# Attention block on Trainium2: the loads of matrices and weights and the position bias moved into the first V stage

## The chip, the cores and the metric

The kernel runs as one program on the 8 NeuronCores of one Trainium2 chip. Each core works on half of one of four images and needs nothing from the others. The metric is the device time in microseconds of the slowest core. Engines are named PE (TensorE), ACT (ScalarE), DVE (VectorE), POOL (GpSimd) and SP (SyncE); SP computes nothing here and only issues DMAs. SP and ACT each issue DMAs into a queue of their own, and both queues are served by the same 16 DMA engines of the core.

## The reference

```python
def layer(x):                       # x: (4, 96, 256, 256) float32
    # shifted-window attention plus a depthwise convolution of V
    n = ln_c(x)                                          # over the 96 channels of a pixel
    V = conv1x1(n, Wv, bv); QK = conv1x1(n, Wqk, bqk)
    qkv = roll(concat([QK, V]), (-4, -4))                # 8x8 windows, 3 heads of 32
    bias = relu(REL @ Wm1 + bm1) @ Wm2 + bm2             # (64, 64, 3): position bias
    a = softmax(q * SCALE @ k.T + bias + MASK) @ v
    conv = depthwise5x5(reflect_pad(V)) + bdw
    x = x + conv1x1(conv + roll(a, (4, 4)), Wp, bp)
    # quantised feed-forward, 96 -> 384 -> 96
    return x + q(relu(q(ln_t(x) @ W1 + b1)) @ W2 + b2)
```

## The kernel before

A core's half image is cut into 4 bands of 32 rows. Each band passes through three stages. In the **V stage** x comes in units of up to 4 blocks of 128 pixels; there are 22 units in the first band (`UNITS`). In the **convolution stage** PE multiplies V by the matrices `conv_own` (6 MB) and `conv_halo` (3 MB), after the borders of V have been copied inside the core by 56 DMAs (`copy_borders`). In the **attention stage** 16 steps (`UN`) run attention and the feed-forward, and the V stage of the next band runs beside them. So a V stage with nothing beside it exists once, at the start, and it is this first V stage and the setup around it that the change touches. Every engine has its program written out by hand; the engines meet only at counted semaphores.

For a unit u of the first V stage: SP loads it (`load_x`, into one of 4 buffers, so unit u waits until unit u-4 is normalised); DVE measures it (`measure`, L766 to L775), POOL takes the power -0.5 (L954), and DVE normalises two of its blocks (L781) and ACT the other two (`normal`, L638). The second half of this, `finish(u)`, is called inside the measurement of unit u+1, so unit u is normalised only once x of unit u+1 has landed. PE turns the blocks (`turn`, L366), ACT stores them (`store_x`), PE multiplies them by `wv_s` (`values`, L374), and ACT stores V in `v_own` (`store_values`). The program of PE puts `first_values(u - 2)` behind `first_turn(u)`.

Around that stands the setup. SP issues the small operands of the position bias (`in_rel`, `in_wm`, `in_bm`, `in_ones`), x of units 1 to 3, and then twelve weights and constants. ACT issues `conv_own` and `conv_halo` as eight DMAs. PE first computes the position bias: two matmuls of 225 columns (L394), then 24 of 3 columns (L400, L401), whose result ACT stores as `near_s`; after the turns of units 0 to 2 follow 16 matmuls with `pick_s` (L410). DVE builds rounded weights and the bias table behind unit 3 (`constants`, L819 to L842); it waits for eleven weights (`s_weights`) and for L410. POOL clears all of `v_own` (L956), `v_all` and `h16_all` before it begins; ACT stores nothing until that is done (`s_zeros`) and until the row of ones (`s_ones`) has come.

Of the kernel before, what the change touches and what calls it, by code (L numbers as in the profile page):

```python
# [6 lines left out]
ACT = mybir.ActivationFunctionType  # L7
# [4 lines left out]
B, C, H, W = 4, 96, 256, 256  # L12
HEADS, HD, WS, SS = 3, 32, 8, 4
# [10 lines left out]
WROWS = BAND // WS  # L24
# [9 lines left out]
UNITS, UNITS_WRAP = MAIN_UNITS + EDGE_UNITS, MAIN_WRAP + EDGE_UNITS  # L34
UNITS_CORE = PLAIN * UNITS + UNITS_WRAP
ROW = C * NB + 1
# [5 lines left out]
CHUNK = 24  # L42
XIN_RING, XN_RING, T_RING = 4, 3, 7
LAG = 2
STEPS = UN + LAG + 4
VH = HD + 1


def build(nc, xr, xw, wqk, wv, wva, wp, bdw, w1, b1, w2, b2, ident, own, halo, pick, rel, wm1, wm2, bm2, ones, masks,
          edges, out):  # L50
    ctx = ExitStack()
    with ctx:
# [246 lines left out]
        @block.sync  # L299
        def _(sp):  # L300
            for k in range(2):
                sp.sem_inc(s_st[k], 16 * UN // 2)

            def flat(t):
                return t.rearrange("p t c -> p (t c)")

            def load_x(band, u, beside):

                if u >= XIN_RING:
                    sp.wait_ge(s_xn, u + 1 - XIN_RING)  # L310
                    if not beside:
                        sp.wait_ge(s_xna, u + 1 - XIN_RING)
                sp.dma_start(flat(xin[u % XIN_RING]), xr[band * UNITS + u]).then_inc(s_xin[u % XIN_RING], 16)

            load_x(0, 0, False)
            sp.dma_start(ident_s[:], ident).then_inc(s_ident, 16)
            sp.dma_start(win[C:C + 1, :, :].rearrange("p b k -> p (b k)"), ones).then_inc(s_ones, 16)
            for dst, src in [(rel_s, rel), (wm1_s, wm1), (wm2_s, wm2), (bm2_s, bm2), (ones_s, ones[:, 0:128])]:
                sp.dma_start(dst, src).then_inc(s_positions, 16)
            for u in range(1, XIN_RING):  # L320
                load_x(0, u, False)
            loads = [(wv_s, wv), (pick_s, pick), (masks_s, masks), (w1_f, w1), (w2_f, w2), (b2_f, b2), (cols[:, 3:6], b1),
                     (wqk_s, wqk), (wva_s, wva), (wp_s, wp), (cols[0:C, 1:2], bdw), (cols[:, 12:16], edges)]
            for n, (dst, src) in enumerate(loads):
                sp.dma_start(dst if isinstance(dst, bass.AP) else dst[:], src).then_inc(s_wv if n == 0 else s_weights, 16)
            for u in range(XIN_RING, UNITS):
                load_x(0, u, False)
            sp.wait_ge(s_setup_done, 1)

            def body(band, wrap, nxt):  # L330
                sp.wait_ge(s_ve, units_of(wrap))
                copy_borders(sp, 0, wrap)
                sp.wait_ge(s_arrived, 4)
                sp.sem_clear(counted)
                sp.sem_clear(s_arrived)
                for e in s_go.values():
                    sp.sem_inc(e, 1)  # L337

                for u in range(0 if wrap else XIN_RING):
                    load_x(band + 1, u, True)  # L340
                for n in range(last_step(nxt)):
                    if n >= 2 and in_range(n + XIN_RING - 2, nxt):
                        load_x(band + 1, n + XIN_RING - 2, True)
                    load, store = chunks(n + 1)[0], chunks(n)[4]
                    if load is not None:
                        if load >= 2:
                            sp.wait_ge(s_t, load - 1)
                        if load >= T_RING:
                            done = load - T_RING
                            sp.wait_ge(s_st[done % 2], 16 * (done // 2 + 1))  # L350
                        sp.dma_start(flat(t_ring[load % T_RING]), xw[band * UN + load]).then_inc(s_xres[load % 2], 16)
                    if store is not None:
                        sp.wait_ge(s_ob, store + 1)
                        sp.dma_start(out[band * UN + store], flat(t_ring[store % T_RING])).then_inc(s_st[store % 2], 16)
            over_bands(sp, body)
            for k in range(2):
                sp.wait_ge(s_st[k], 16 * UN // 2)

        @block.tensor
        def _(pe):  # L360
# [17 lines left out]
            def first_turn(u):  # L378

                pe.wait_ge(s_xn, u + 1)  # L380
                pe.wait_ge(s_xna, u + 1)
                if u >= 2:
                    pe.wait_ge(s_xh, u - 1)
                turn(u, turn_bank(u))

            def first_values(u):

                if u >= 3:
                    pe.wait_ge(s_ve, u - 2)
                values(u, u % 3)  # L390

            pe.wait_ge(s_positions, 16 * 5)
            for k in range(2):
                mm(ps[:, k, 0:225], wm1_s[:, 128 * k:128 * k + 128], rel_s, start=True, stop=True).then_inc(s_hid, 1)  # L394
            for i in range(WS):
                o = ps[0:120, 2, 3 * i:3 * i + 3]
                for k in range(2):
                    if i == 0:
                        pe.wait_ge(s_hid_e, k + 1)
                    mm(o, hid[:, k, 15 * (7 - i):15 * (15 - i)], wm2_s[:, k, :], start=(k == 0), stop=False)  # L400
                last = mm(o, ones_s[:, 0:120], bm2_s, start=False, stop=True)  # L401
            last.then_inc(s_near, 1)
            pe.wait_ge(s_ident, 16)
            for u in range(3):
                first_turn(u)
            pe.wait_ge(s_near_e, 1)
            pe.wait_ge(s_weights, 16 * 11)
            for half in range(2):
                for j in range(WS):
                    last = mm(ps[64 * half:64 * half + 64, 3, 24 * j:24 * j + 24], pick_s[:, half, j, :], near_s,  # L410
                              start=True, stop=True)
            last.then_inc(s_bias, 1)
            pe.wait_ge(s_wv, 16)
            first_values(0)
            for u in range(3, UNITS):
                first_turn(u)
                first_values(u - 2)
            for u in range(UNITS - 2, UNITS):
                first_values(u)
            pe.wait_ge(s_setup_done, 1)  # L420
# [193 lines left out]
        def _(act):  # L614
            def copy(o, i, scale=1.0):
                return nc.scalar.activation(o, i, ACT.Copy, scale=scale)  # L616
# [25 lines left out]
            def store_values(u, bank, wrap=False):  # L642

                act.wait_ge(s_v, u + 1)
                edge, first, n = unit_of(u, wrap)

                def put(t, row, b, n):
                    return copy(view(v_own, PAD + ROW * row + b, 128, (NB, C), (1, n)),
                                ps[:, bank, C * t:C * (t + n)].rearrange("p (b c) -> p c b", b=n))
                if edge:  # L650
                    last = put(0, 0, first, n)
                    if not wrap:
                        last = put(0, WROWS + 1, first, n)
                else:
                    row, b = divmod(first, NB)
                    head = min(n, NB - b)
                    last = put(0, 1 + row, b, head)
                    if head < n:
                        last = put(head, 2 + row, 0, n - head)
                last.then_inc(s_ve, 1)  # L660

            for c in range(0, C, CHUNK):
                act.dma_start(conv_own[:, c:c + CHUNK, :], own[:, c:c + CHUNK, :]).then_inc(s_mats, 16)
            for c in range(0, C, CHUNK):
                act.dma_start(conv_halo[:, c:c + CHUNK, :], halo[:, c:c + CHUNK, :]).then_inc(s_mats, 16)
            for k in range(2):
                act.wait_ge(s_hid, k + 1)
                nc.scalar.activation(hid[:, k, :], ps[:, k, 0:225], ACT.Relu).then_inc(s_hid_e, 1)
            act.wait_ge(s_near, 1)
            copy(near_s, ps[0:120, 2, 0:24]).then_inc(s_near_e, 1)  # L670
            act.wait_ge(s_ones, 16)
            act.wait_ge(s_zeros, 1)
            for k in range(UNITS + 3):
                if k < UNITS:
                    normal(k, k + 1)
                if 2 <= k < UNITS + 2:
                    store_x(k - 2, turn_bank(k - 2))
                if k >= 3:
                    store_values(k - 3, (k - 3) % 3)

            def body(band, wrap, nxt):
                act.wait_ge(s_ve, units_of(wrap))
# [69 lines left out]
        def _(dve):  # L752
# [92 lines left out]

            for u in range(UNITS):
                unit(u)
                if u == 3:
                    constants()
                    dve.sem_inc(s_setup_done, 1)  # L850
            for tile in finish(UNITS - 1):
# [96 lines left out]
        def _(pool):  # L948
# [4 lines left out]
                pool.wait_ge(s_stat, count)  # L953
                gp.tensor_tensor(small[:, k, 2, lo:hi], small[:, k, 1, lo:hi], power[:, lo:hi], ALU.pow).then_inc(s_rl, 1)  # L954

            gp.memset(v_own[:], 0.0)  # L956
            gp.memset(v_all, 0.0)
            gp.memset(h16_all, 0.0).then_inc(s_zeros, 1)
            for u in range(UNITS):
# [213 lines left out]
```

## Time and profile before

| what | value |
|---|---|
| median of 3 runs | 994.83 us (994.0 to 997.38) |
| profiled execution, its own time | 1001.02 us |
| span of its slowest core, core 0 | 999.2 us |
| spans of the other cores | 982.7 to 990.3 us |
| first V stage on core 0, from start to the first border copy | 99.35 us |

The profiled execution lies 6.2 us above the median. A span counts from a core's first instruction to its last, and 1.8 us of the execution's own time lie outside it. The first V stage is a tenth of the span. All work behind it waits for its last V values, so a time at which it ends moves everything behind it.

### The profile page before, as it was taken

The numbers are of one execution on the slowest core, as the hardware profiler recorded it, in microseconds if no ns is written. First come the engines' busy times: TensorE is split into PE (matmuls) and PEld (weight loads), VectorE is DVE, ScalarE is ACT, GpSimd is POOL, SyncE is SP. The second block draws the span as 40 slices with busy tenths as digits, with TensorE's granted clock in tenths as the row PEclk, the third lists the DMA queues.
The fourth block names the chain that finished last, engine by engine and source line by source line (L and its number), as shares of the span: only waits on it lengthen the run. The fifth ranks groups of instructions, "written<-read, shape, count | busy, mean of one in ns | idle before, by whom it ended". The sixth has DMA issues, their size and how long they took to land. (4 is left out here: it accounts for less than half of the span.)

```text
span 999.2 us, 34774 instructions; the slowest of 8 cores (982.7 to 999.2 us)
## 1 busy us (share of the span) xinstructions
PE 823.3 (82%) x13965; PEld 635.9 (64%) x13965; DVE 691.1 (69%) x2417; ACT 594.7 (60%) x1220; POOL 586.0 (59%) x515
## 2 busy tenths in 40 slices
PE   0678888999976888999977988999977797789984
PEld 0566766677754766677755866677755585667762
DVE  0276168999975157999986167899977025478887
ACT  0158037889854046889864046889854103679984
POOL 4133025788885024788886025788887100479998
PEclk9999989999987879999996988999986687999996
DMA  9622611112112711122121611112113360001111
GB/s 270 190 80 65 137 50 42 51 57 73 59 63 64 118 49 50 34 73 68 55 65 57 134 53 41 45 62 74 54 61 95 53 113 23 18 18 53 54 50 55
DMA packets 45860, 70.63 MB, mean 71 GB/s; under 512 B 6976, under 2 KB 44552, under 8 KB 45184
## 3 DMA queue, kind: packets, MB, share of 16 engines
q1 hardware_dynamic: 39073, 51.82, 18.6%
q10 hardware_dynamic: 6624, 16.54, 6.3%
q8 instruction: 114, 1.87, 0.8%
q14 instruction: 49, 0.40, 0.1%
HBM read 41.55 MB, written 12.58 MB: 54 GB/s over the span
## 5 line engine op out<-in xcount | busy, mean ns | idle before, releaser
L616 ACT ACTIVATE kept<-ps 64x256 f32<-64x256 f32 (+3 forms) x384 | 188.0, 490 | 198.2 <-issue 117.9
L616 ACT ACTIVATE area<-ps 128x384 f32<-128x384 f32 (+4 forms) x449 | 221.1, 552 | 132.3 <-PE ps L606 50.6
L954 POOL TENSOR_TENSOR small<-small,power 128x4 f32<-128x4 f32 (+3 forms) x109 | 143.7, 1318 | 94.1 <-DVE small L775 91.3
L984 POOL TENSOR_TENSOR area<-area 128x768 f32<-128x768 f32 x64 | 94.1, 1470 | 89.7 <-DVE area L896 89.3
L781 DVE TENSOR_SCALAR area<-kept,meanvar,small 128x96 f32<-128x96 f32 x315 | 139.1, 496 | 0.3 <-issue 0.3
L860 DVE COPY v_own<-ps 128x476 f32<-128x476 f32 (+2 forms) x58 | 37.9, 657 | 135.3 <-PE ps L473 135.3
L374 PE MATMUL ps<-wv_s,win 97*64 97x96 f32 x1428 | 94.8, 282 | 32.9 <-ACT win L616 28.5
L939 DVE TENSOR_SCALAR area<-area,cols 128x512 f16<-128x512 f16 x192 | 111.6, 634 | 0.2
L1007 POOL CAST area<-area 128x1536 fp8e5<-128x1536 f16 x64 | 96.7, 1511 | 24.8 <-DVE area L939 24.7
L374 PEld LDWEIGHTS ps<-wv_s,win 97*64 97x64 f32 x1428 | 77.2, 159 | 52.2 <-issue 32.6
L889 DVE TENSOR_TENSOR area<-ps,table 128x384 f32<-128x384 f32 x144 | 66.1, 504 | 55.7 <-PE ps L441 53.4
L529 PEld LDWEIGHTS ps<-kept,area 128*64 128x64 f32 x1536 | 69.5, 145 | 43.1 <-issue 38.7
L766 DVE BATCH_NORM_STATS2 stats<-kept 128x6 f32<-128x96 f32 x357 | 65.3, 244 | 45.7 <-DMA kept<-in_xr 35.0
L529 PE MATMUL ps<-kept,area 128*64 128x66 f32 x1536 | 83.6, 238 | 10.4 <-ACT v_own L616 9.4
L429 PE MATMUL ps<-win,wqk_s 97*64 97x512 f32 x256 | 79.2, 696 | 11.0 <-issue 4.2
L975 POOL MEMSET area<- 1x512 f32 x4 | 2.1, 520 | 145.7 <-SPq L337 145.7
L991 POOL TENSOR_TENSOR area<-area,v_own 128x384 f32<-128x384 f32 x64 | 77.7, 1214 | 4.3 <-DVE area L918 4.1
L537 PE MATMUL ps<-area,w_s 96*128 96x512 f16 x192 | 75.5, 424 | 0.4 <-DVE area L889 0.4
L366 PE MATMUL ps<-ident_s,area 128*96 128x128 f32 x357 | 66.8, 318 | 8.7 <-ACT win L616 6.8
L473 PE MATMUL ps<-area,conv_halo 64*64 64x68 f32 (+1 forms) x1536 | 60.7, 231 | 15.4 <-DMA area<-v_own 15.3
L616 ACT ACTIVATE v_own<-ps 128x384 f32<-128x384 f32 (+3 forms) x120 | 55.7, 498 | 23.8 <-PE ps L374 23.8
L473 PEld LDWEIGHTS ps<-area,conv_halo 64*64 64x64 f32 x1536 | 54.1, 137 | 19.8 <-DMA area<-v_own 16.9
(73 smaller groups left out, 1587.8 us busy)
## 6 DMA issues: line engine op xcount, KB each, us to landing
kept<-in_xr SPq DMA_DIRECT2D x93, 192.0 KB, 2.5
area<-in_xw SPq DMA_DIRECT2D x64, 192.0 KB, 2.5
out<-area SPq DMA_DIRECT2D x64, 192.0 KB, 1.9
conv_own<-in_own ACTq DMA_DIRECT2D x4, 1536.0 KB, 17.7
area<-v_own SPq DMA_DIRECT2D x40, 102.0 KB
area<-v_own ACTq DMA_DIRECT2D x40, 102.0 KB
conv_halo<-in_halo ACTq DMA_DIRECT2D x4, 768.0 KB, 29.5
area<-v_own SPq DMA_DIRECT2D x60, 25.5 KB
```

Of the source, the lines that this page charges most:

```text
L374: last = mm(ps[64 * h:64 * h + 64, bank, C * t:C * t + C], normal_x(u, wrap)[:, t, 64 * h:64 * h + 64], wv_s[:], start=True, stop=True)
L429: q = mm(ps[64 * i:64 * i + 64, first, :], wqk_s[:, 64 * i:64 * i + 64], x, start=True, stop=True)
L473: last = mm(out_of(g, k, w), conv_halo[64 * w:64 * w + 64, c0 + k, :], view(area, NB * (c0 + k), 64, (ROW, rows), (1, NB), at=64 * w), sta ...
L529: last = mm(o, pt_s[:, 2 * h + a, 64 * b:64 * b + 64], v_s[back % 2][:, 2 * a + b, :, VH * h:VH * h + VH], start=True, stop=True)
L537: mm(ps[:, bank, :], w1_s[:, 128 * h:128 * h + 128], ht[c3 % 2], start=True, stop=True).then_inc(s_f1, 1)
L616: return nc.scalar.activation(o, i, ACT.Copy, scale=scale)
L781: return v.tensor_scalar(xn[u % XN_RING][:, t, 0:c], xin[u % XIN_RING][:, t, 0:c], meanvar[:, u % 3, 4 + t, 0:1], small[:, u % 3, 2, 4 + t ...
L939: last = v.tensor_scalar(y[:, j, :], y[:, j, :], cols[:, 9 + j:10 + j], 0.0, ALU.add, ALU.max)
L954: gp.tensor_tensor(small[:, k, 2, lo:hi], small[:, k, 1, lo:hi], power[:, lo:hi], ALU.pow).then_inc(s_rl, 1)
L984: gp.tensor_tensor(pp, pp, rowmax.unsqueeze(2).broadcast_to([128, 12, 64]), ALU.subtract).then_inc(s_sub, 1)
L991: gp.tensor_tensor(o_s, o_s, conv_tile(back), ALU.add).then_inc(s_oa, 1)
L1007: gp.tensor_copy(z8[c3 % 2], y16[c3 % 2], saturate=False).then_inc(s_z8, 1)
```

## The change

Nothing is computed otherwise; instructions change places. `POSITIONS_AT` is 7 and `MATRICES_AT` is 2.

```diff
@@ SP
             load_x(0, 0, False)
             sp.dma_start(ident_s[:], ident).then_inc(s_ident, 16)
+            load_x(0, 1, False)
             sp.dma_start(win[C:C + 1, :, :].rearrange("p b k -> p (b k)"), ones).then_inc(s_ones, 16)
+            sp.dma_start(wv_s[:], wv).then_inc(s_wv, 16)
+            for u in range(2, XIN_RING):
+                load_x(0, u, False)
             for dst, src in [(rel_s, rel), (wm1_s, wm1), (wm2_s, wm2), (bm2_s, bm2), (ones_s, ones[:, 0:128])]:
                 sp.dma_start(dst, src).then_inc(s_positions, 16)
-            for u in range(1, XIN_RING):
-                load_x(0, u, False)
-            loads = [(wv_s, wv), (pick_s, pick), (masks_s, masks), (w1_f, w1), (w2_f, w2), (b2_f, b2), (cols[:, 3:6], b1),
+            loads = [(pick_s, pick), (masks_s, masks), (w1_f, w1), (w2_f, w2), (b2_f, b2), (cols[:, 3:6], b1),
                      (wqk_s, wqk), (wva_s, wva), (wp_s, wp), (cols[0:C, 1:2], bdw), (cols[:, 12:16], edges)]
-            for n, (dst, src) in enumerate(loads):
-                sp.dma_start(dst if isinstance(dst, bass.AP) else dst[:], src).then_inc(s_wv if n == 0 else s_weights, 16)
             for u in range(XIN_RING, UNITS):
                 load_x(0, u, False)
+                for dst, src in loads[3 * (u - XIN_RING):3 * (u - XIN_RING) + 3]:
+                    sp.dma_start(dst if isinstance(dst, bass.AP) else dst[:], src).then_inc(s_weights, 16)
@@ PE
+            def positions():
+                pe.wait_ge(s_positions, 16 * 5)
...
+            def near():
...
+            def bias():
+                pe.wait_ge(s_near_e, 1)
+                pe.wait_ge(s_weights, 16 * 11)
...
             pe.wait_ge(s_ident, 16)
-            for u in range(3):
-                first_turn(u)
...
+            first_turn(0)
+            first_turn(1)
             pe.wait_ge(s_wv, 16)
-            first_values(0)
-            for u in range(3, UNITS):
+            for u in range(2, UNITS):
                 first_turn(u)
                 first_values(u - 2)
+                if u == POSITIONS_AT:
+                    positions()
+                if u == POSITIONS_AT + 1:
+                    near()
+                if u == POSITIONS_AT + 3:
+                    bias()
@@ ACT
-            for c in range(0, C, CHUNK):
-                act.dma_start(conv_own[:, c:c + CHUNK, :], own[:, c:c + CHUNK, :]).then_inc(s_mats, 16)
-            for c in range(0, C, CHUNK):
-                act.dma_start(conv_halo[:, c:c + CHUNK, :], halo[:, c:c + CHUNK, :]).then_inc(s_mats, 16)
...
+                if k == POSITIONS_AT:
+                    for part in range(2):
+                        act.wait_ge(s_hid, part + 1)
+                        nc.scalar.activation(hid[:, part, :], ps[:, 3 + part, 0:225], ACT.Relu).then_inc(s_hid_e, 1)
+                if k == POSITIONS_AT + 2:
+                    act.wait_ge(s_near, 1)
+                    copy(near_s, ps[0:120, 7, 0:24]).then_inc(s_near_e, 1)
+                if MATRICES_AT <= k < MATRICES_AT + C // CHUNK:
+                    c = CHUNK * (k - MATRICES_AT)
+                    act.dma_start(conv_own[:, c:c + CHUNK, :], own[:, c:c + CHUNK, :]).then_inc(s_mats, 16)
+                    act.dma_start(conv_halo[:, c:c + CHUNK, :], halo[:, c:c + CHUNK, :]).then_inc(s_mats, 16)
@@ DVE
-                if u == 3:
+                if u == POSITIONS_AT + 6:
                     constants()
@@ POOL
-            gp.memset(v_own[:], 0.0)
+            gp.memset(v_own[:, 0:PAD], 0.0)
+            gp.memset(view(v_own, PAD + ROW - 1, 128, (ROW, WROWS + 2)), 0.0)
+            gp.memset(v_own[:, PAD + (WROWS + 2) * ROW:], 0.0)
```

On the queue of SP the start of the program read as follows before; a row is an instruction with its line, what it writes and reads, and its shape as partitions x elements (`in_xr` is x, `in_wm` both `wm1` and `wm2`).

```order
L325 DMA wv_s<-in_wv 97x96
L325 DMA area<-in_pick 120x1024
L325 DMA area<-in_masks 128x192
L325 DMA area<-in_w 96x384
L325 DMA area<-in_w 128x288
L325 DMA area<-in_b 128x96
L325 DMA cols<-in_b 128x3
L325 DMA wqk_s<-in_wqk 97x192
L325 DMA wva_s<-in_wva 97x99
L325 DMA wp_s<-in_wp 97x96
L325 DMA cols<-in_bdw 96x1
L325 DMA cols<-in_edges 128x4
```

With the change the same place of SP's queue, from x of unit 5 on, reads:

```order
L314 DMA kept<-in_xr 128x384
L330 DMA area<-in_w 128x288
L330 DMA area<-in_b 128x96
L330 DMA cols<-in_b 128x3
L314 DMA kept<-in_xr 128x384
L330 DMA wqk_s<-in_wqk 97x192
L330 DMA wva_s<-in_wva 97x99
L330 DMA wp_s<-in_wp 97x96
L314 DMA kept<-in_xr 128x384
L330 DMA cols<-in_bdw 96x1
L330 DMA cols<-in_edges 128x4
L314 DMA kept<-in_xr 128x384 x14
```

The loads of `wqk`, `wva` and `wp` now stand between x of unit 6 and x of unit 7; before, all twelve stood between x of unit 3 and x of unit 4.

On ACT the change puts the matrix loads between the units (L655 normalises, L633 stores x or V):

```order
L633 ACTIVATE win<-ps 96x512
L697 DMA conv_own<-in_own 128x3072
L698 DMA conv_halo<-in_halo 128x1536
L655 ACTIVATE area<-kept,small 128x96 x2
L633 ACTIVATE win<-ps 96x512
L633 ACTIVATE v_own<-ps 128x96x4 x2
L697 DMA conv_own<-in_own 128x3072
L698 DMA conv_halo<-in_halo 128x1536
```

This is steps 2 and 3; steps 4 and 5 issue the third and fourth pair. Before, all eight stood at the head of ACT's program.

On PE the position bias stands after the change between units 7 and 11 (L369 turns, L377 multiplies by `wv_s`, L399 is the former L394, L408 and L409 the former L400 and L401, L418 the former L410):

```order
L399 MATMUL ps<-area 128x225 x2
L369 MATMUL ps<-ident_s,area 96x128 x4
L377 MATMUL ps<-wv_s,win 64x96 x8
L408 MATMUL ps<-area 120x3 x2
L409 MATMUL ps<-area 120x3
```

The last two rows are there eight times; then come the turns and values of two units, and L418. All of this stood ahead of the first values before.

## Rows read from the trace of the kernel before

**Rows 1.** Cores: span and granted clock of the slowest
```profile
core 0: 999.2 us, clock 0.910
```

**Rows 2.** Waits to 110 us, core 0: who waited for what, us, times, longest
```profile
DVE stats L766 <- DMA kept<-in_xr: 31.4, 8, 17.5
PE ps L394 <- DMA area<-in_ones: 27.8, 1, 27.8
DVE identh_s L819 <- DMA cols<-in_edges: 7.5, 1, 7.5
```

**Rows 3.** Timeline, the first issues on SP and ACT and the first memset
```profile
0.74 8.32 POOL L956 MEMSET v_own<- 128x9862 f32 x1 [0.29 <-POOLq L1157]
0.74 2.50 ACTq L663 DMA_DIRECT2D conv_own<-in_own  x4
0.88 0.41 SPq L313 DMA_DIRECT2D kept<-in_xr  x1
...
3.27 2.77 ACTq L665 DMA_DIRECT2D conv_halo<-in_halo  x4
```

**Rows 4.** Landing of x, 22 units, us from issue
```profile
DMA to landing us min/median/max: 2.2/2.4/32.0
```

**Rows 5.** DMA queues, 12 to 20 us (q10 ACT's, q1 SP's): packets, MB, share
```profile
q10 hardware_dynamic: 236, 2.54, 92.6%
q1 hardware_dynamic: 236, 0.11, 5.6%
```

**Rows 6.** Landing of the matrices: own, then halo (us from issue)
```profile
DMA to landing us min/median/max: 9.3/17.7/25.0
...
DMA to landing us min/median/max: 26.1/29.5/33.5
```

**Rows 7.** DMA queues, 42 to 49 us: packets, MB, rate, sizes
```profile
DMA packets 262, 0.15 MB, mean 21 GB/s; under 512 B 151, under 2 KB 261, under 8 KB 261
```

**Rows 8.** Timeline, 27 to 58 us: start, us, instruction, idle before
```profile
27.82 1.86 PE L394 MATMUL ps<-area 3*128 3x225 f32 x4 [27.82 <-DMA area<-in_ones]
29.61 1.08 PE L400 MATMUL ps<-area 128*120 128x3 f32 x4
40.88 0.19 ACT L616 ACTIVATE area<-ps 120x24 f32<-120x24 f32 x1 [10.80 <-PE ps L401]
51.12 0.23 DVE L819 CAST identh_s<-ident_s 128x128 f16<-128x128 f32 x1 [7.47 <-DMA cols<-in_edges]
51.23 2.86 PE L410 MATMUL ps<-area 120*64 120x24 f32 x29 [5.59 <-DMA cols<-in_edges]
55.16 0.90 DVE L842 TENSOR_TENSOR table<-table,area 128x192 f32<-128x192 f32 x3
56.83 0.82 ACT L638 ACTIVATE area<-kept,small 128x96 f32<-128x96 f32 x2 [12.39 <-DVE small L788]
```

**Rows 9.** Timeline of PE, 58 to 99 us: some turns and values
```profile
58.27 1.06 PE L366 MATMUL ps<-ident_s,area 128*96 128x128 f32 x4 [2.52 <-ACT win L616]
70.42 1.09 PE L366 MATMUL ps<-ident_s,area 128*96 128x128 f32 x4
76.44 1.55 PE L374 MATMUL ps<-wv_s,win 97*64 97x96 f32 x16
79.89 0.61 PE L366 MATMUL ps<-ident_s,area 128*96 128x128 f32 x4
80.43 0.88 PE L374 MATMUL ps<-wv_s,win 97*64 97x96 f32 x16
95.25 0.61 PE L366 MATMUL ps<-ident_s,area 128*96 128x128 f32 x4 [0.33 <-ACT win L616]
99.37 1.08 PE L429 MATMUL ps<-win,wqk_s 97*64 97x512 f32 x4 [0.63 <-ACT v_own L616]
```

**Rows 10.** Core 6, timeline of PE, 66 to 70 us
```profile
68.25 0.88 PE L374 MATMUL ps<-wv_s,win 97*64 97x96 f32 x16
```

**Rows 11.** One stretch, core 0: length, PE busy, PEld, DVE, ACT, POOL, granted clock
```profile
72.00:79.00 7.00, 7.00 (x60) 5.21 (x57) 5.03 (x36) 4.63 (x12) 2.95 (x4) 1.00 0.30 87
```

More of the change, by code:

```diff
@@ L44 @@
 LAG = 2
+POSITIONS_AT, MATRICES_AT = 7, 2
 STEPS = UN + LAG + 4
@@ L390, in first_values @@
                 values(u, u % 3)
[L392 to L396, printed above, removed]
-                for k in range(2):
[L398 to L401, printed above, removed]
@@ L402, in _ @@
-            last.then_inc(s_near, 1)
-            pe.wait_ge(s_ident, 16)
-            for u in range(3):
-                first_turn(u)
[L406 to L412, printed above, removed]
+            def positions():
+                pe.wait_ge(s_positions, 16 * 5)
+                for k in range(2):
+                    mm(ps[:, 3 + k, 0:225], wm1_s[:, 128 * k:128 * k + 128], rel_s, start=True, stop=True).then_inc(s_hid, 1)
@@ new lines, in near @@
+            def near():
+                for i in range(WS):
+                    o = ps[0:120, 7, 3 * i:3 * i + 3]
+                    for k in range(2):
+                        if i == 0:
+                            pe.wait_ge(s_hid_e, k + 1)
+                        mm(o, hid[:, k, 15 * (7 - i):15 * (15 - i)], wm2_s[:, k, :], start=(k == 0), stop=False)
+                    last = mm(o, ones_s[:, 0:120], bm2_s, start=False, stop=True)
+                last.then_inc(s_near, 1)
+            def bias():
+                pe.wait_ge(s_near_e, 1)
+                pe.wait_ge(s_weights, 16 * 11)
+                for half in range(2):
+                    for j in range(WS):
+                        last = mm(ps[64 * half:64 * half + 64, 3, 24 * j:24 * j + 24], pick_s[:, half, j, :], near_s,
+                                  start=True, stop=True)
+                last.then_inc(s_bias, 1)
@@ L660, in store_values @@
                 last.then_inc(s_ve, 1)
-            for c in range(0, C, CHUNK):
-                act.dma_start(conv_own[:, c:c + CHUNK, :], own[:, c:c + CHUNK, :]).then_inc(s_mats, 16)
-            for c in range(0, C, CHUNK):
-                act.dma_start(conv_halo[:, c:c + CHUNK, :], halo[:, c:c + CHUNK, :]).then_inc(s_mats, 16)
[L666 to L670, printed above, removed]
             act.wait_ge(s_ones, 16)
```

## The prediction

> **What bounds the kernel now.** I read the spans first [rows 1]: core 0 is the slowest, with 999.2 us, and the profiled execution took 1001.02 us. The change touches only what lies ahead of the first border copy, so I read the waits up to 110 us next [rows 2]. The reader is to see that two engines stand still there for want of DMAs: DVE waits 31.4 us for x, and PE waits 27.8 us for the last small operand of the position bias. The rows on the start say why [rows 3]: ACT issues all 9.4 MB of matrices from 0.74 us on, and SP's first load comes beside them. The timeline from 27 us [rows 8] then shows a serial setup: position matmuls from 27.82 us, `near` until 40.88, DVE's wait for the weights until 51.12, the table until 56.06, and at 56.83 ACT normalises its half of unit 3. The turn of unit 3 stands at 58.27 us [rows 9]. From there the V stage runs in a steady cycle and ends at 99.35 us. So the stretch up to 58 us, in which 3 units get done, is what could be won.
>
> **How the two queues share the engines.** In the rows of the queues [rows 5] SP and ACT moved the same number of packets in 8 us, 236 each, though ACT's are of 12 KB and SP's of 0.5 KB on average. That is one packet of one queue and then one of the other, whatever their sizes. It explains why x of unit 1 took nearly 30 us [rows 2, 4]: all of SP's packets ahead of it paid for one of ACT's each. ACT moved 2.54 MB in 8 us, 0.3175 MB per us, so 9.4 MB take 29.7 us; each engine carries 64 of its packets (8 loads of 128 rows over 16 engines). The landings agree [rows 6]: the last of them comes 33.5 us after its issue at some 5.3 us, at 38.8 us.
>
> **One DMA engine for 97 rows.** Between 42 and 49 us [rows 7] only `wqk`, `wva` and `wp` were under way, and 262 packets moved at 21 GB/s. The 16 engines together moved 2.65 MB in 8 us under load [rows 5], 331 GB/s or 20.7 each. So these three loads of 97 rows each run on one engine, at 7 us / 262 = 0.027 us a packet, 291 packets in 7.8 us. Before, they came when the matrices were done. In the changed order they stand in SP's queue between x of unit 6 and x of unit 7, and a sixteenth of x of unit 7 must pass the same engine behind them.
>
> **The change part by part.** The sum is made for core 0.
>
> *The start.* x of unit 0 lands at 0.88 + 2.4 = 3.3 us [rows 3, 4]. The memset of 8.32 us shrinks to slivers, and POOL is ready at about 3.3; nothing waits for it. Ahead of unit 2 the one engine carries the 42.5 KB of ones (2.1 us at 20.7 GB/s) and `wv` (97 x 0.027 = 2.6), so x of unit 2 lands at about 9.7 us and unit 3 soon behind. Units 0 to 2 are normalised by about 13.2 us, and with one store ACT issues the first matrix pair at about 13.8; I let it move from 15.8 on, two us behind its issue. The later pairs follow every 3 to 4 us, each needing 29.7 / 4 = 7.4 us to move, so ACT's queue stays filled until it has all moved. The issues cost ACT 2.50 + 2.77 = 5.3 us [rows 3], hidden in the starvation that comes next.
>
> *The new wait.* SP has issued x of unit 6 and the three 97-row loads at about 14 us. x of unit 6 gets through. On the one engine 64 packets of ACT then take turns with 64 of SP. That takes 29.7 us plus 64 small packets, 2 us: until 15.8 + 31.7 = 47.5 us. Of the 291 packets and the few ahead of unit 7 some 235 are left; 235 x 0.027 = 6.3 us, until 53.8. With its own packets and the landing, x of unit 7 is there at about 55.3 us. Unit 6 is normalised only in the measurement of unit 7, from about 56.5 us, and its turn comes 1.44 us behind ACT's part as at unit 3 (56.83 to 58.27 [rows 8, 9]), at 58.1 us. So before and after have a turn at the same time, of unit 3 before and of unit 6 after. Three units at the cycle there, 2.47 us (five units from 58.27 to 70.42, 12.15 / 5 = 2.43, and 2.5 behind it), are 7.4 us, with the 0.2 us **7.6 us won**.
>
> *The position bias on the path.* Before, it lay in the dead time. Now it stands in PE's program from unit 7 on, behind the starvation. L394 takes 1.8 us (27.82 to 29.61), `near` 11.3 (29.61 to 40.88), L410 2.9 [rows 8]. PE had no slack in this cycle: 7.00 us busy of 7.00 [rows 11]. ACT must wait in step 7 for L394 before it can normalise unit 8, and PE for that: two stores and a normalisation more, about 1.5 us. Together **17.5 us lost** at the slow level of the clock. `constants` takes DVE 5.0 us, from 51.12 to 56.06 [rows 8], of which the wait for L410 is a part. Before unit 13 DVE is ahead, since PE sits in `near`; behind the wait 2 us of table (from L410's end at 54.1 to 56.06) and a unit's measurement stand, which costs some **1.3 us**.
>
> *The clock.* The granted clock reads 1.00 throughout, yet 16 values matmuls take 1.55 us until 77 us and 0.88 from 79 us on [rows 9]: 1.2 and then 2.4 GHz. PE was last idle before 70.42, and with the rise the cycle falls from 2.47 to 1.7 us (79.89 to 95.25, nine units). The 11 us of three-column matmuls before did not raise it: what followed ran slow. By turns: unit 9's comes at 58.1 + 3 x 2.47 + 1.8 + 1.5 + 11.3 = 80.1 us. If the clock rises right there, three units before that of before (12), the gain is 3 x 0.77 = 2.3 us and half of L410, 1.45. **3.8 us won**; nothing, if the rise again comes as far behind PE's last idle time as it did.
>
> **The sum:** -7.6 + 17.5 + 1.3 - 3.8 = +7.4 us. The other way round: turn of unit 9 at 80.1, twelve cycles of 1.7 (20.4), 1.45, 1.3, and the 4.1 us from the last turn to the end (95.25 to 99.35 [rows 9]) make 107.4 us against 99.35, which is the same within the rounding of the cycles. The rest of the program is the same and moves as a whole. On the median, 994.83 + 7.4 = 1002.2 us; the profiled execution, 6.2 us above it, moves likewise, to 1008.4. Bounds of the likeliest case: +11.2 with the late rise of the clock, +3 with the landing of unit 7 some 3 us earlier and a part of `near` at the fast level; 998 to 1006.5.
>
> The Trainium skill ("DMA: Bandwidth & Descriptors", Queues, rings and completion order) has a DMA engine drain a whole packet, typically 9 to 17 descriptors of one queue, before it turns to the other. By that the three loads would need about 33 turns, not 291. Taken alone it would make the sum about -5, the second rival below; the equal counts of [rows 5], with loads of 24 and 512 bytes a row under way, speak for turns of one row.
>
> **The rivals.** *The clock rises before `near`.* On core 6 the values ran in 0.88 us already at 68.25 us [rows 10], and nine us of work lie between 58.1 and the start of `near` at 67.3. Then `near` costs 5.6, L410 1.45, and the 7.6 us are worth less: about +1 us, 996. Against it: core 0 needed until 79 us, and the slowest core sets the time. Chance 0.15.
>
> *SP's rows pass several at a time (faster).* If ten small rows go by for one of ACT's, 291 rows need 30 turns, about 15 us of ACT's packets, and 7.8 of their own: x of unit 7 lands at about 39 us. Units 8 and 9 then still take turns with the rest of the matrices until 48, so unit 8 is turned about 12 us before my forecast: 7.4 - 12 = -5 us, 990. From turns of about this length on the change wins. Against it stand the equal counts [rows 5]. Chance 0.13.
>
> *The three loads hold nothing up.* If the one engine gets through them by 25 us, only the pairing with the matrices slows x, and the whole position bias falls into that time: up to 20 us are won, 975. Only [rows 2] with its 31.4 us of waiting speaks for it; [rows 7] speaks against. Chance 0.07.
>
> **How the numbers follow.** Less than 0.3%, 3 us, can't be told from no change. My forecast has 0.65, the first rival 0.15, the second 0.13, the third 0.07. Slower: 0.65 less a little that lands under +3, plus a little of the first rival, 0.65. Same: 0.14. Faster: 0.21. The range from 986 to 1008 us holds the forecast, the first rival and most of the second, and leaves out the third and the far ends.
>
> **What the profile after would show.** Right: a gap on DVE in front of the measurement of unit 7, from about 20 us to about 55, ended by x; PE without a turn in the same gap; a DMA stretch of some 21 GB/s just before it ends; `near` at 67 us with 11 us; the first border copy at 107 us. Wrong: x of unit 7 on the spot or another unit starved, `near` in idle time, a clock that rises earlier, or a first border copy before 99 us.

## The result and the profile after

The changed kernel takes 1008.48 us in the median, the kernel before 994.41 in the same rounds. The ratio is 1.0131, with a 95% interval from 1.0104 to 1.0157: **slower by 1.3%, 13 us**. The medians given here and below are of all runs; the ratios leave out the slow ones, in which the cores of a die show a lower clock and take longer (one run of the changed kernel, with 1023.32 us), which is why the two medians differ by 14.1 us. The forecast was 1002.2, +7.4 us, in a range from 986 to 1008. The direction and most of the mechanism were right; one term of the sum, the clock, had the wrong sign, so that the time came out at the very end of the range (1.0131 times the 994.83 on which the forecast stood is 1007.9) and outside the 998 to 1006.5 of the likeliest case.

The profiled execution has its slowest core in core 6, with 1005.5 us. The waits up to 120 us answer to [rows 2] (who waited for what, us in total, times, longest):

```profile
core 6 of [0, 1, 2, 3, 4, 5, 6, 7], span 1005.5 us
engine line waited for: us in total, times, longest us
POOL small L973 <- DVE small L794: 79.3, 22, 20.5
DVE stats L785 <- DMA kept<-in_xr: 42.5, 8, 19.8
...
ACT area L633 <- PE ps L409: 10.5, 1, 10.5
```

DVE waits more for x than before, 42.5 us instead of 31.4, and its longest wait of 19.8 us is the starvation that the forecast describes. ACT now waits 10.5 us for `near` in the V stage. The timeline of the same core (start, length, instruction, idle before) shows the places one by one:

```profile
3.45 0.74 DVE L785 BATCH_NORM_STATS2 stats<-kept 128x6 f32<-128x96 f32 x4 [2.30 <-DMA kept<-in_xr]
...
32.25 0.74 DVE L785 BATCH_NORM_STATS2 stats<-kept 128x6 f32<-128x96 f32 x4 [12.98 <-DMA kept<-in_xr]
...
53.83 0.74 DVE L785 BATCH_NORM_STATS2 stats<-kept 128x6 f32<-128x96 f32 x4 [19.82 <-DMA kept<-in_xr]
...
56.19 1.06 PE L369 MATMUL ps<-ident_s,area 128*96 128x128 f32 x4 [18.71 <-ACT win L633]
...
60.65 1.87 PE L399 MATMUL ps<-area 3*128 3x225 f32 x4
64.25 1.06 PE L369 MATMUL ps<-ident_s,area 128*96 128x128 f32 x4 [1.73 <-ACT win L633]
65.23 1.55 PE L377 MATMUL ps<-wv_s,win 97*64 97x96 f32 x16
66.71 0.96 PE L408 MATMUL ps<-area 128*120 128x3 f32 x4
...
77.75 1.09 PE L369 MATMUL ps<-ident_s,area 128*96 128x128 f32 x4
...
82.61 3.16 PE L418 MATMUL ps<-area 120*64 120x24 f32 x32
...
98.12 0.64 PE L369 MATMUL ps<-ident_s,area 128*96 128x128 f32 x4
98.69 0.88 PE L377 MATMUL ps<-wv_s,win 97*64 97x96 f32 x16
...
106.83 0.61 PE L369 MATMUL ps<-ident_s,area 128*96 128x128 f32 x4 [0.35 <-ACT win L633]
...
110.95 1.08 PE L446 MATMUL ps<-win,wqk_s 97*64 97x512 f32 x4 [0.63 <-ACT v_own L633]
```

x of unit 0 is there at 3.45 us, x of unit 6 at 32.25, x of unit 7 at 53.83 (forecast 55.3). The turn of unit 6 comes at 56.19 (58.1). From 60.65 on the position bias stands on PE: `near` takes from 66.71 to 77.75, 11.0 us, and while it runs the other engines do next to nothing. Unit 9 is turned at 77.75 (80.1). Up to here the forecast holds within 2.4 us. Then the clock stays low: the turns follow every 2.50 us, with L418 once between them, to 98.12, where [rows 9] had the rise at unit 12; here it comes at unit 16.

The queues between 34 and 46 us, the counterpart of [rows 5] and [rows 7]:

```profile
DMA packets 520, 4.09 MB, mean 341 GB/s; under 512 B 52, under 2 KB 80, under 8 KB 298
## 3 DMA queue, kind: packets, MB, share of 16 engines
q10 hardware_dynamic: 492, 4.07, 95.9%
q1 hardware_dynamic: 28, 0.02, 1.5%
```

ACT's queue moved 492 packets over 16 engines; without the 52 of under 512 bytes they are 440 rows of 12 or 6 KB, 27.5 on each engine. SP's moved 28 in all, the rows of `wqk`, which alone was open on SP's side. On the one engine on which it lay, one packet of 768 bytes went by for each one of 12 or 6 KB. They went singly: in each single microsecond from 34 to 42 SP's queue moved 1 to 5 packets, never a group of ten. Equal counts alone, as in [rows 5], would also fit groups of ten on either side. SP itself stood meanwhile in the issue of `wva`:

```profile
15.54 23.38 SPq L330 DMA_DIRECT2D wva_s<-in_wva  x1
38.97 9.39 SPq L330 DMA_DIRECT2D wp_s<-in_wp  x1
48.46 2.30 SPq L314 DMA_DIRECT2D kept<-in_xr  x1
```

So x of unit 7 was not even issued before 48.46 us. The forecast had all three loads issued by about 14 us.

### The profile page after: what moved, and what is told of

The parts are those of the page before. It is cut to its first block and busy times, and to the rows that moved or that the text cites. A ratio compares the mean times of both kernels' runs of the same rounds, so it can differ in the third digit from the quotient of the medians.

```text
span 1005.5 us, 34776 instructions; the slowest of 8 cores (997.5 to 1005.5 us)
## 1 busy us (share of the span) xinstructions
PE 821.3 (82%) x13965; PEld 635.4 (63%) x13965; DVE 689.8 (69%) x2417; ACT 594.3 (59%) x1220; POOL 578.1 (58%) x517
## 3 DMA queue, kind: packets, MB, share of 16 engines
q1 hardware_dynamic: 39073, 51.82, 18.8%
## 5 line engine op out<-in xcount | busy, mean ns | idle before, releaser
L633 ACT ACTIVATE kept<-ps 64x256 f32<-64x256 f32 (+3 forms) x384 | 187.9, 489 | 200.0 <-issue 120.2
L633 ACT ACTIVATE area<-ps 128x384 f32<-128x384 f32 (+4 forms) x449 | 220.4, 553 | 127.8 <-PE ps L623 47.6
L973 POOL TENSOR_TENSOR small<-small,power 128x4 f32<-128x4 f32 (+3 forms) x109 | 143.6, 1317 | 113.1 <-DVE small L794 110.3
L800 DVE TENSOR_SCALAR area<-kept,meanvar,small 128x96 f32<-128x96 f32 x315 | 136.1, 486 | 0.3 <-issue 0.3
L377 PE MATMUL ps<-wv_s,win 97*64 97x96 f32 x1428 | 94.5, 283 | 34.9 <-ACT win L633 30.7
L377 PEld LDWEIGHTS ps<-wv_s,win 97*64 97x64 f32 x1428 | 76.9, 159 | 54.2 <-issue 34.7
L369 PE MATMUL ps<-ident_s,area 128*96 128x128 f32 x357 | 66.8, 317 | 50.4 <-ACT win L633 36.5
L369 PEld LDWEIGHTS ps<-ident_s,area 128*96 128x96 f32 x357 | 42.5, 145 | 59.8 <-DVE area L800 37.4
L633 ACT ACTIVATE v_own<-ps 128x384 f32<-128x384 f32 (+3 forms) x120 | 55.7, 498 | 27.2 <-PE ps L377 27.2
```

The source lines that it names most:

```text
L369: last = tp(ps[0:C, bank, 128 * t:128 * t + 128], xn[u % XN_RING][:, t, :], ident_s[:])
L377: last = mm(ps[64 * h:64 * h + 64, bank, C * t:C * t + C], normal_x(u, wrap)[:, t, 64 * h:64 * h + 64], wv_s[:], start=True, stop=True)
L800: return v.tensor_scalar(xn[u % XN_RING][:, t, 0:c], xin[u % XIN_RING][:, t, 0:c], meanvar[:, u % 3, 4 + t, 0:1], small[:, u % 3, 2, 4 + t ...
```

## The experiments

In all runs the time follows the end of the first V stage, within 3 us. The table gives, for each kernel, the mean over the 8 cores of the start of the first border copy (in some the first matmul behind it, within 0.1 us), when 16 values matmuls ran in 0.88 us on the cores, and the medians. On some cores the clock rose early as well and was low again at one of the next units; these rises stand in brackets. The kernel before took 994.8 us in the rounds of e1, e2, e3 and e5 and 995.6 in those of e4, e6, e7 and e8.

| kernel | V stage ends, us | clock rises, us | median, us | ratio to before (95%) |
|---|---|---|---|---|
| before | 97.4 | 68 to 79 | 994.4 | |
| changed | 111.5 | 84 to 101 (core 3 also at 19) | 1008.5 | 1.0131 (1.0104 to 1.0157) |
| e1_split | 104.4 | 75 to 97 (cores 4 and 6 also at 18 and 21) | 1003.0 | 1.0081 (1.0051 to 1.0111) |
| e2_bias_early | 92.7 | 65 to 78 | 991.5 | 0.9948 (0.9921 to 0.9975) |
| e3_constants_late | 113.0 | 84 to 100 (core 5 also at 20) | 1010.6 | 1.0153 (1.0127 to 1.0179) |
| e4_paddings | 98.4 | 71 to 86 | 995.8 | 0.9990 (0.9964 to 1.0017) |
| e5_best | 92.0 | 62 to 75 (cores 3 and 5 also at 43) | 988.3 | 0.9930 (0.9899 to 0.9961) |
| e6_near_out | 101.9 | 82 to 93, core 7 at 106 (core 0 also at 20) | 999.4 | 1.0043 (1.0017 to 1.0069) |
| e7_matrices_head | 110.7 | 85 to 98 (cores 5 and 7 also at 47) | 1007.8 | 1.0110 (1.0081 to 1.0139) |
| e8_one_queue | 81.0 | 21 to 76, low again in between on seven cores | 979.6 | 0.9817 (0.9766 to 0.9868) |

**The three loads of 97 rows, cut into 96 and 1.**

```diff
-                    sp.dma_start(dst if isinstance(dst, bass.AP) else dst[:], src).then_inc(s_weights, 16)
+                    dst = dst if isinstance(dst, bass.AP) else dst[:]
+                    if dst.shape[0] == C + 1:
+                        sp.dma_start(dst[C:C + 1], src[C:C + 1]).then_inc(s_weights, 16)
+                        dst, src = dst[0:C], src[0:C]
+                    sp.dma_start(dst, src).then_inc(s_weights, 16)
```

> The changed kernel, with each of the three loads of 97 rows cut into 96 rows and 1 row, at the same place of the queue. Theory A (the 97 rows run on one DMA engine and x of unit 7 stands behind them): the loads spread over 16 engines, six rows each; ahead of x of unit 7 stand some 60 packets per engine instead of 300 on one, nearly as many as the matrices have, so x of unit 7 lands near 45 us instead of 54, the V stage ends some 9 us earlier, at about 102 us, and the time is about 1000. Rival B (the matrices' bytes alone set when x of unit 7 lands, whatever row count the weights have): x of unit 7 lands near 54 as before, about 1008.

x of units 6 and 7 on core 0, and the queues between 34 and 46 us on core 1, the slowest:

```profile
33.31 0.74 DVE L789 BATCH_NORM_STATS2 stats<-kept 128x6 f32<-128x96 f32 x4 [14.33 <-DMA kept<-in_xr]
49.46 0.74 DVE L789 BATCH_NORM_STATS2 stats<-kept 128x6 f32<-128x96 f32 x4 [14.39 <-DMA kept<-in_xr]
```

```profile
q10 hardware_dynamic: 442, 3.75, 90.9%
q1 hardware_dynamic: 453, 0.27, 8.1%
```

x of unit 7 came at 49.46 us on core 0 and between 44.9 and 49.5 on the eight, instead of 53 to 57, and the two queues again moved equal numbers of packets, now 442 and 453 on all engines, where the uncut loads had 492 and 28. With the same bytes at the same place the V stage ends 7 us earlier, as theory A had it and B excludes. The gain of 7 us is less than the 9 expected, and the time is 1003.0 instead of about 1000. Part of that should be the small loads ahead of units 6 and 7: `b1` has 128 rows of 12 bytes, as many packets as x of a unit. No run takes them out.

**The position bias ahead of the starvation.**

```diff
-POSITIONS_AT, MATRICES_AT = 7, 2
+POSITIONS_AT, MATRICES_AT = 2, 2
```

> The changed kernel with POSITIONS_AT 2 instead of 7: the position matmuls stand at units 2 and 3 and L418 at unit 5, ahead of the starvation, constants behind unit 8. Theory A (the position bias costs its full length because it stands behind the starvation): 1.8 + 11 + 3 us of PE fall into idle time, and with the hand-offs the V stage ends 16 to 19 us earlier, at 92 to 95 us; time 990 to 993, a little faster than before. Rival B (PE had slack there and the loss has another cause): within 3 us of 1008.

Two rows of its slowest core, the first part of `near` and L418:

```profile
24.35 0.96 PE L408 MATMUL ps<-area 128*120 128x3 f32 x4
...
56.89 3.18 PE L418 MATMUL ps<-area 120*64 120x24 f32 x32 [16.48 <-DMA cols<-in_edges]
```

The V stage ends at 92.7 us, 18.8 earlier than with the change, and the time is 991.5, within what A expected. `near` runs from 24.35 to 35.4 us, in time in which PE waited in the changed kernel too (on core 6 from 22.0 to 34.9 us, for x of unit 6). The edit moves something else as well: in step 2 ACT first has to wait for L399 and store what it gives, so the first matrix pair goes out at 19.2 us instead of 13.6, and x of unit 6 is there by 21 us instead of 32. x of unit 7 hardly gains by it: on six cores it comes at 53.5 to 56.4 us as before, on cores 4 and 7 at 45.1 and 41.2. So the bias's place is the largest single part of the loss.

**Constants behind unit 20.** In the changed kernel the clock rose at 84 to 87 us on four cores, and on these PE then stood still for 1.8 us behind DVE's constants. Core 7 shows what followed:

```profile
88.53 0.88 PE L377 MATMUL ps<-wv_s,win 97*64 97x96 f32 x16
91.18 1.06 PE L369 MATMUL ps<-ident_s,area 128*96 128x128 f32 x4 [1.77 <-ACT win L633]
92.17 1.55 PE L377 MATMUL ps<-wv_s,win 97*64 97x96 f32 x16
...
101.72 0.88 PE L377 MATMUL ps<-wv_s,win 97*64 97x96 f32 x16
```

```diff
-                if u == POSITIONS_AT + 6:
+                if u == UNITS - 2:
```

> The changed kernel with constants behind unit 20 instead of unit 13. Theory A (on the cores where the clock rose at 84 to 87 us, DVE's constants let PE stand idle 1.8 us and the clock fell back for 12 us): no such fall, those cores end the V stage at about 107 us instead of 112; cores whose clock rose only after 95 us stay at 110 to 111, so the slowest of eight gains 0 to 3 us: 1005 to 1008. Rival B (constants cost their 5 us of DVE wherever they stand): all cores as before, 1008, with an idle stretch of PE near unit 20.

The time is 1010.6, no gain. On cores 1 and 2, whose clock rose at 84, there is no fall behind unit 13, and they end at 109.2 and 108.4, where the cores with the fall ended at 110.8 to 112.4. But the gap returned near the end, with 3.00 us on core 1:

```profile
98.23 0.88 PE L377 MATMUL ps<-wv_s,win 97*64 97x96 f32 x16
102.11 0.61 PE L369 MATMUL ps<-ident_s,area 128*96 128x128 f32 x4 [3.00 <-ACT win L633]
102.65 1.32 PE L377 MATMUL ps<-wv_s,win 97*64 97x96 f32 x16
103.91 1.09 PE L369 MATMUL ps<-ident_s,area 128*96 128x128 f32 x4
```

And on the six others the clock rose only at 87 to 100 us, so they end at 113 to 117. The time lies above what either theory gave. Behind unit 20 the constants cost every core a gap of 2.2 to 3.4 us. Behind unit 13 the four cores whose clock was still low had no gap, and the four others paid 1.8 us and the clock. For the slowest core neither place is better.

**Only the paddings cleared, in the kernel before.** The edit is the change's own three memsets.

> The kernel before, with only the memset changed: the paddings of V cleared instead of all of it. Both theories on the loads and the bias say nothing waits for that memset: POOL is ready at 3 us instead of 11, the V stage ends where it did, at about 97 us, time 994 to 995. Rival: the 8 us memset delays the first power on POOL and with it unit 0, and the start moves earlier by some us: then 990 or less.

995.8 us against 995.6, ratio 0.999: nothing waits for that memset, as the forecast had it.

**Most of `near` left out.**

```diff
-                for i in range(WS):
+                for i in range(1):
...
-                    copy(near_s, ps[0:120, 7, 0:24]).then_inc(s_near_e, 1)
+                    copy(near_s.rearrange("p (i h) -> p i h", h=HEADS),
+                         ps[0:120, 7, 0:3].unsqueeze(1).broadcast_to([120, WS, HEADS])).then_inc(s_near_e, 1)
```

> The changed kernel with 3 of the 24 three-column matmuls of near; the other seven eighths are left out, and the one result is copied eight times, so the position bias is not the reference's. Theory A (near costs its length, 9.7 us of 11, and besides keeps TensorE's clock low, so that it rises units later than before): the clock rises by about 80 us on nearly all cores, the V stage ends at 97 to 99 us, time 994 to 996. Rival B (near costs its length only, the clock rises by chance): the V stage ends at about 102 us, time about 999, and the rises scatter from 75 to 95 us.

999.4 us and a V stage that ends at 101.9: 9.6 us less, just the length left out. The clock rose at 82 to 93 us on seven cores, where A had about 80, and on core 7 only within the last 48 values matmuls. PE was through with `near` about 10 us earlier, but the rises are not 10 us earlier. So B holds, and `near` is not what kept the clock low. Core 7 is worth a look (start and end, length, then busy time with instructions of PE, weight loads, DVE, ACT and POOL, granted clock, DMA share and rate):

```profile
69.00:77.00 8.00, 8.00 (x72) 7.00 (x73) 3.16 (x21) 4.79 (x12) 2.11 (x2) 1.00 0.20 57
77.00:107.00 30.00, 29.92 (x256) 23.12 (x255) 15.70 (x108) 18.13 (x44) 8.21 (x8) 1.00 0.13 39
```

PE was busy for 37.92 of 38 us, and yet 16 values matmuls still took 1.55 us at 100.86, the 1.2 GHz level. Only the last 48 show the rise:

```profile
100.86 1.55 PE L377 MATMUL ps<-wv_s,win 97*64 97x96 f32 x16
103.36 3.62 PE L377 MATMUL ps<-wv_s,win 97*64 97x96 f32 x48
```

The 1.00 in the column of the granted clock does not speak against the low level. Ahead of a core's first change of level the column reads 1.00 even at the low level, here and in [rows 11]; behind it the column tells the two apart. Core 7 of the changed kernel, first at the high level and then back at 1.55 us:

```profile
85.00:90.00 5.00, 4.41 (x74) 3.70 (x70) 3.04 (x21) 2.60 (x7) 0.00 (x0) 1.00 0.28 82
92.00:100.00 8.00, 8.00 (x66) 6.03 (x66) 6.51 (x48) 5.36 (x15) 4.65 (x5) 0.50 0.32 89
```

**The matrices at the head of ACT again.**

```diff
+            for c in range(0, C, CHUNK):
+                act.dma_start(conv_own[:, c:c + CHUNK, :], own[:, c:c + CHUNK, :]).then_inc(s_mats, 16)
+            for c in range(0, C, CHUNK):
+                act.dma_start(conv_halo[:, c:c + CHUNK, :], halo[:, c:c + CHUNK, :]).then_inc(s_mats, 16)
             act.wait_ge(s_ones, 16)
```

(and out of the steps 2 to 5).

> The changed kernel with the matrices issued at the head of ACT's program again, as before the change; all else as changed. Theory A (whichever units the matrices meet, SP's rows take turns with 64 packets of ACT, and the three loads of 97 rows then cost their own 8 us): units 2 and 3 wait for wv behind the matrices until about 41 us, unit 7 lands near 60, the turn of unit 6 comes at about 61 us and the V stage ends 3 to 6 us later than with the change: time 1010 to 1014. Rival B (moving the matrices behind the first units is what made the kernel slower): back to 995 to 1000.

The turns of units 1, 5 and 6 on core 0:

```profile
40.63 1.06 PE L369 MATMUL ps<-ident_s,area 128*96 128x128 f32 x4 [12.79 <-ACT area L655]
...
50.10 1.06 PE L369 MATMUL ps<-ident_s,area 128*96 128x128 f32 x4 [0.44 <-ACT win L633]
...
56.85 1.06 PE L369 MATMUL ps<-ident_s,area 128*96 128x128 f32 x4 [4.20 <-ACT win L633]
```

1007.8 us, not to be told from the change's 1008.5. Most of the starvation has moved from unit 7 to the first units, and unit 6 is turned at 56.85, where the change has 56.19. I had expected 61, and a time of 1010 to 1014: x of unit 7 came at 54.5 us and not near 60. It came 8.4 us behind x of unit 6, so the three loads cost their full time, but PE had units to work on and stood still for only 4.2 us of it. B, by which the matrices' new place did the harm, falls clearly: within what can be measured that move neither costs nor wins anything in this kernel.

**Weights late, bias early, constants late.** This was meant as the better version.

```diff
+WEIGHTS_AT, BIAS_AT = 14, 18
...
-                for dst, src in loads[3 * (u - XIN_RING):3 * (u - XIN_RING) + 3]:
+                for dst, src in (loads[3 * (u - WEIGHTS_AT):3 * (u - WEIGHTS_AT) + 3] if u >= WEIGHTS_AT else []):
```

with `POSITIONS_AT` 2, the cut loads of e1, L418 at unit 18 and constants at unit 20.

> The changed kernel with the position bias at units 2 and 3, all weights behind x of units 14 to 17 with the 97-row loads cut into 96 and 1, L418 at unit 18, constants behind unit 20. Theory A (packets of SP and ACT take turns one by one, so what counts is how many rows of SP stand ahead of x): during the matrices, about 16 to 47 us, a unit of x costs 8 turns, 4 us, so unit 13 is there at about 48 us, then 2.5 us a unit; the V stage ends at 75 to 82 us against 97 before, time 974 to 980. Rival B (the matrices hold x up by their bytes, and x stands still until they have landed): units 7 on from 45 us, the V stage ends at about 90, time about 987.

988.3 us is faster than both kernels, but the V stage ends at 92.0, 10 us later than A and 2 us later than B. The numbers are B's, its mechanism is not: x of units 7 and 8 came at 32.1 and 37.3 us, while the matrices were under way, and not from 45 on. What A had missed: x of unit 13 is measured near 60 us instead of 48, and the likely reason is ACT's order. The store of `near` now stands in ACT's step 4, ahead of two of the four matrix pairs, and holds them up until 35.48 and 37.35 us (20.12 and 33.60 in the changed kernel); the first pair goes out at 19.42 instead of 13.58. No run tests that alone. On core 0:

```profile
35.37 0.45 PE L374 MATMUL ps<-ident_s,area 128*96 128x128 f32 x1
...
49.91 1.06 PE L374 MATMUL ps<-ident_s,area 128*96 128x128 f32 x4 [4.67 <-ACT win L638]
55.15 1.06 PE L374 MATMUL ps<-ident_s,area 128*96 128x128 f32 x4 [2.70 <-ACT win L638]
58.92 1.06 PE L374 MATMUL ps<-ident_s,area 128*96 128x128 f32 x4 [1.23 <-ACT win L638]
...
83.20 0.84 PE L374 MATMUL ps<-ident_s,area 128*96 128x128 f32 x4 [3.15 <-ACT win L638]
```

Units 8 to 10 still come only every 4 to 5 us, at 50 to 59 us, and the constants at unit 20 cost a gap of 3.15 us and the fast clock.

**Everything on one queue.** SP issues the matrices itself, 6 channels at a time, each pair behind a unit of x; ACT issues none.

```diff
+PIECE = 6
...
+                if MATRICES_AT <= u < MATRICES_AT + C // PIECE:
+                    c = PIECE * (u - MATRICES_AT)
+                    sp.dma_start(conv_own[:, c:c + PIECE, :], own[:, c:c + PIECE, :]).then_inc(s_mats, 16)
+                    sp.dma_start(conv_halo[:, c:c + PIECE, :], halo[:, c:c + PIECE, :]).then_inc(s_mats, 16)
@@ PE
+            positions()
+            near()
             pe.wait_ge(s_ident, 16)
```

with `MATRICES_AT` 5, the cut loads of e1, L418 at unit 9 and constants at unit 11.

> The changed kernel with the matrices on SP's queue in 16 pieces of 6 channels, each behind a unit of x from unit 5 on; the 97-row loads cut into 96 and 1; the position bias up to near ahead of unit 0, its operands right behind x of unit 0; L418 at unit 9, constants at unit 11. Theory A (one queue keeps its order, so x of a unit waits for one piece of the matrices, under 2 us, and nothing starves): the turn of unit 0 comes at 17 to 19 us, then 2.5 us a unit; with L418 and constants the V stage ends at 72 to 78 us, time 969 to 976. Rival B (the matrices' bytes hold x up in any order): a stretch of waiting for x of 10 us or more, the V stage ends after 85, time over 982.

979.6 us, **1.8% under the kernel before** (0.9766 to 0.9868) and 29 us under the changed one. The kernel differs from the changed one in five things at once (the queue, the size of the pieces, the cut loads, the place of the bias, that of the constants), so the run does not say what the single queue is worth alone. The V stage ends at 81.0, 16.4 us earlier than before, 3 to 9 us later than A gave. On core 0:

```profile
DVE stats L787 <- DMA kept<-in_xr: 24.8, 16, 4.8
...
PE ps L408 <- DMA area<-in_ones: 5.8, 1, 5.8
```

No wait for x is longer than 4.8 us, where it was 19.8. That there are still sixteen of them, 24.8 us in all, is the part that A had not. I put it down to the weights at units 5 and 6 and the pieces together, which would ask more of the DMA engines there than a unit's time holds; no run separates them.

## Why the prediction was right, and where it was wrong

*The start and the two queues: right in what decided.* x of unit 0 came at 3.4 us, ACT's first matrix issue at 13.63 (13.8), and SP's rows took turns with ACT's one for one: 28 on the one engine against 27.5. The Trainium skill ("DMA: Bandwidth & Descriptors", Queues, rings and completion order) lets an engine drain typically 9 to 17 descriptors of one queue before it switches. The trace disagrees here, with 1 to 5 packets of SP in each microsecond. The prediction's -5 for that rule took a turn of ACT's to be one row all the same; with turns of ten on both sides the shares, and with them the time, would hardly be others than with turns of one. The second rival, in which ten of SP's rows go by for one of ACT's, falls with the 28 against 27.5, and the third with x of unit 7 at 53.8 us.

*"x of unit 6 gets through": wrong, at no cost to the sum.* It came at 32.25 us, behind a wait of 12.98, since the three small loads ahead of it had to take turns as well. The prediction had itself named another starved unit as a sign of being wrong. ACT's fourth pair went out at 33.5 instead of about 23. SP was to have issued the three loads by 14 us, but stood in them until 48.46. As x of unit 7 was later still, nothing of the sum hung on either.

*The 97 rows on one engine: right.* x of unit 7 came at 53.8 us on cores 0 and 6 (52.96 to 56.69 on the eight), forecast 55.3; e1_split shows that the row count did it. In the sum: unit 6 turned at 56.2 instead of 58.1, so 9.5 us won instead of 7.6.

*The position bias: right.* Unit 6 to unit 9 took 21.6 us (56.19 to 77.75), forecast 22.0. The forecast's start of `near`, 67.3 us, leaves out the 1.5 us of ACT's work that its turn of unit 9 at 80.1 counts; the sum is not touched. e2_bias_early gives 18.8 us back, e6_near_out 9.6 for `near` alone.

*The clock: the term that failed.* I had 3.8 us won, "if the clock rises right there", at unit 9. It rose at unit 16 on cores 0 and 6, four units later than before the change, so that it cost time where it was to win some. From the turn of unit 9 to that of unit 21 it took 29.1 us (77.75 to 106.83), where the forecast had 20.4 + 1.45 + 1.3 = 23.2: 5.9 us more. The 1.3 us for `constants` were not paid on these cores, whose turns kept to 2.50 us behind L418, so the clock's part of the miss is 7.2. On the four cores on which it rose at 84 to 87 us it fell back after an idle time of 1.8 us behind the constants, so that they gained nothing either. The place of the rise was taken from one core of one execution.

*The base: too late by 2 us.* I summed on core 0, whose V stage ended at 99.35, the latest of the eight; the cores' mean was 97.4, since their clocks had risen up to 10 us sooner. With the change the mean is 111.5 (109.2 to 113.1).

Clock, base and the early units account for the miss. Core 0's end was reckoned by its times at 107.4, 8.0 behind 99.35. Unit 9 came 2.3 us earlier than reckoned, and the stretch behind it took 5.9 more, which makes 111.0 and is what core 0 and core 6 show. That is 13.6 us behind the mean of before, and the mean of the eight cores moved by 14.1; the time moved by 13. That the profiled execution came out at 1007.33 us, close to the 1008.4 forecast for it, is luck: the one of before lay 6.2 us above its median, the one after lies below its own.

*The first rival*, a clock that rises ahead of `near` and makes it cheap, happened on no core of this execution. On core 3 the clock rose at 19 us, but was low again at 36.3, and its `near` took 11 us too.

What stays open is what makes the clock rise. The runs rule out two answers: the thin matmuls of `near` (e6_near_out, 21 of 24 left out) and waits of PE alone (core 7 there, over 36 us without one at the low level). Rises at 18 to 47 us, on some cores of the changed kernel and of e1, e3 and e5 to e8, show that it also can come early. No run here shows what decides it.

## What to carry to other kernels

When two queues share the DMA engines, count packets, not bytes: here a row of 768 bytes beside the matrices waited for a row of 6 or 12 KB each time. A load of 97 rows put them all on one engine, and cut into 96 and 1 it no longer did; look for such a load ahead of one that is waited for, and cut off the odd row or move it. And before serial setup work is moved out of dead time, look for dead time that remains: the same matmuls cost 17 us behind the starvation, and their place ahead of it gave 18.8 us back.

## What the runs showed of the hardware that was not expected

SP stood 23.4 us in the issue of one load of 97 rows and 9.4 in that of the next, so a DMA that is slow on one engine also held up the issue of everything behind it. TensorE stayed at its 1.2 GHz level through more than 36 us without idle time on one core, and fell back to it from 2.4 GHz after 1.8 us of idle time on four. When the clock rose moved the end of a core's V stage by up to 8 us: in e6_near_out core 2, which rose at 85.75 us, ended at 99.4, and core 7, which rose at 106, at 107.6.
